# GpSimd waits for its row gathers to land after every sixth one, in the batch loop of an attention and expert kernel

**Profiler page.** The page is one execution under the profiler, slowest core; times in us unless marked ns, Lnnn a source line. Parts: engine busy times, 40 slices in busy tenths (PEclk is TensorE's granted clock), DMA queues, the critical chain, the costliest instruction groups (busy, mean ns, idle before and its releaser), DMA issues.

```text
span 1678.2 us, 30725 instructions
## 1 busy us (share of the span) xinstructions
PE 1592.5 (95%) x9092; PEld 732.2 (44%) x9092; DVE 1494.7 (89%) x4205; ACT 1438.7 (86%) x2787; POOL 1104.1 (66%) x1009
## 2 busy tenths in 40 slices
PE   7999999999979998999999999979999999999998
PEld 6742222222222222222222222222222899988887
DVE  6887789999979998999999999979997787868777
ACT  5689999999988998999999999979999777844342
POOL 3204567777787787777777777877775633366654
PEclk9999999999999999999999999999999999999999
DMA  5621211212212111212112121111311465434233
GB/s 191 246 78 58 64 39 51 61 51 60 60 43 61 51 52 50 61 49 61 54 56 60 51 59 50 46 49 45 97 46 29 140 209 184 153 120 126 85 104 113
DMA packets 79354, 136.89 MB, mean 82 GB/s; under 512 B 22512, under 2 KB 44912, under 8 KB 79216
## 3 DMA queue, kind: packets, MB, share of 16 engines
q0 software_dynamic: 31744, 69.27, 14.7%
q1 hardware_dynamic: 47472, 65.93, 11.9%
HBM read 95.24 MB, written 39.85 MB: 80 GB/s over the span
## 4 chain that ended last, share of the span: by engine, by line
DVE 29%; PE 28%; ACT 26%; issue 7%; DMA 3%; POOL 1%; SPq 0%; POOLq 0%; DVEq 0%; ACTq 0%
PE ps L908 16%; ACT arena L1056 16%; DVE arena L1301 15%; ACT arena L1104 8%; PE ps L870 8%; PE ps L882 3%; DVE arena L1445 2%; DMA arena<-kv_rows,gidx 2%; DVE arena L1475 2%; DVE arena L1465 1%; DVE idx L1432 1%; DVE smax L1456 1%; DVE top L1425 1%; DVE arena L1431 1%; DVE arena L1450 1%
## 5 line engine op out<-in xcount | busy, mean ns | idle before, releaser
L703 POOL DMA_INDIRECT arena<-kv_rows,gidx x800 | 875.8, 1095 | 350.8 <-issue 219.0
L870 PE MATMUL ps<-arena,w2t 128*64 128x512 f32 x4096 | 923.3, 599 | 38.7 <-DVE arena L1301 35.0
L1104 ACT ACTIVATE arena<-ps,b 128x1024 f32<-128x1024 f32 x512 | 769.6, 1544 | 29.0 <-PE ps L870 28.6
L870 PEld LDWEIGHTS ps<-arena,w2t 128*64 128x64 f32 x4096 | 279.0, 137 | 674.6 <-issue 535.3
L1056 ACT ACTIVATE arena<-ps,h_now 128x256 f32<-128x256 f32 x864 | 449.3, 891 | 0.0
L1056 ACT ACTIVATE arena<-ps,arena 128x256 f32<-128x256 f32 x756 | 413.9, 989 | 0.0
L1301 DVE TENSOR_SCALAR arena<-h_now 128x256 f32<-128x256 f32 x1184 | 371.0, 370 | 19.2 <-PE ps L870 19.0
L1301 DVE TENSOR_SCALAR arena<-arena 128x256 f32<-128x256 f32 x1184 | 370.7, 371 | 11.0 <-PE ps L870 10.7
L882 PE MATMUL ps<-arena,w3win 128*32 128x512 f32 x2048 | 247.2, 600 | 12.7 <-ACT arena L1104 12.7
L882 PEld LDWEIGHTS ps<-arena,w3win 128*32 128x32 f32 x2048 | 53.6, 109 | 196.7 <-issue 148.1
L671 POOL DMA_INDIRECT slot_inputs<-xstage,istage x64 | 81.2, 1268 | 83.9 <-issue 58.0
(11 more groups left out here) (156 smaller groups left out, 2077.9 us busy)
## 6 DMA issues: line engine op xcount, KB each, us to landing
arena<-kv_rows,gidx POOLq DMA_INDIRECT x800
slot_inputs<-arena SPq DMA_DIRECT2D x16, 640.0 KB, 3.9
arena<-slot_inputs SPq DMA_DIRECT2D x40, 256.0 KB, 3.2
slot_outputs<-arena SPq DMA_DIRECT2D x40, 256.0 KB, 2.3
arena<-in_L_attn_x_dram SPq DMA_DIRECT2D x16, 256.0 KB, 3.0
xn_rows<-arena SPq DMA_DIRECT2D x16, 256.0 KB, 3.8
xstage<-xn_rows SPq DMA_DIRECT2D x16, 256.0 KB
arena<-in_L_attn_x_dram SPq DMA_DIRECT2D x8, 512.0 KB, 4.0
```

The costliest lines, as they stand in the source:

```text
L703: pool.indirect_dma_start(out=kvg[:, h, r, :], out_offset=None, in_=kv_dram, in_offset=bass.IndirectOffsetOnAxis(ap=gidx[:, h, r:r + 1], a ...
L870: last = nc.tensor.matmul(ps_l2(n)[v * G2:(v + 1) * G2, u, :], w2t[:, :], r1[:, n % R1, 4 * u + 2 * v:4 * u + 2 * v + 2, :], start=True, s ...
L1104: nc.scalar.activation(r2[:, n % R2, :].rearrange("p (u n) -> p u n", u=2), ps_l2(n), ACT.Relu, bias=b2[:, 0:1]).then_inc(r2_done, 1)
```

**Timings so far.**

| what | value |
|---|---|
| time, median of 3 (lowest, highest) | 1683.08 us (1679.29, 1691.34) |
| the profiled execution: its time, its span | 1679.98 us, 1678.2 us |
| TensorE busy | 1592.5 us (95%) |
| VectorE busy | 1494.7 us (89%) |
| ScalarE busy | 1438.7 us (86%) |
| GpSimd busy | 1104.1 us (66%), 800 gathers of it 875.8 us |
| granted TensorE clock | 0.993 |
| queue of GpSimd's indirect DMAs | 31744 packets, 69.27 MB, 14.7% of 16 engines |

**Task.**

```python
# x: (16, 256, 256); xn = layernorm(x), normalized once more inside the attention
h = jnp.einsum('bsd,fd->bsf', xn, W1)                            # F = 128
pair = jax.nn.relu(h[:, :, None, :] - h[:, None, :, :] + b1)     # every pair of 256 x 256 tokens
pair = jax.nn.relu(jnp.einsum('bijf,gf->bijg', pair, W2) + b2)   # G = 64
sim = jnp.einsum('bijg,og->bijo', pair, W3)[..., 0] + b3[0]
sim = sim.at[:, diag, diag].set(0.0)
_, top_idx = jax.lax.top_k(sim, 25)                              # 25 of 256 keys for each query
...
# softmax attention of 32 heads of 2 over those 25 keys only
scores = jnp.einsum('bhid,bhjd->bhij', q, k) / math.sqrt(2) + mask
attn = jax.nn.softmax(scores, axis=-1)
ao = jnp.einsum('bhij,bhjd->bhid', attn, v)
out = ao @ Wout.T + bout
...
x = x + attention(xn) + (routed experts + shared mlp)(xn)
```

**Modification.** Before the gathers with r = 6, 12, 18 and 24 of a tile, after the pacing wait, GpSimd also waits until the r gathers of this tile that were issued so far have all landed. It applies to the 28 tiles of the batch loop whose gathers are paced (batches 0 to 13), so to 112 places; the last four tiles have `paced` = 0 and are left as they are.

```diff
@@ -395,6 +395,7 @@
         ROWS_AHEAD = 2
         LAG = 3
         GATHER_AT = 9
+        IN_A_ROW = 6
         PREP = 2 * CT
         SM = JC + 1
         SLOTS_S = NCH * SM
@@ -698,6 +699,8 @@
                 for r in rows:
                     if r and r < paced:
                         pace(b, h * (ROW - TOPK) + r)
+                        if r % IN_A_ROW == 0:
+                            wait_alone(pool, "pool", gathered[h], b * (16 * TOPK) + 16 * r)
                     if r >= paced and t >= NT - 4:
                         hold(*gather_turn(t, r))
                     pool.indirect_dma_start(
```

**Estimate beforehand.** GpSimd's gather rate was taken to bound the batch loop. Added: 149 us for batches 1 to 11, 8 us each for 12 and 13, 5 us for batch 0, less 15 us; 1683 + 155 = 1838 us, range 1775 to 1885.

**Effect.** The edit cost 14.3% of the run time.

The kernel became slower: 1918.32 us (1914.72 to 1931.67) against 1682.45 us (1662.62 to 1697.16), a ratio of 1.143 with a 95% interval of 1.139 to 1.147, or 236 us. The forecast was 1838 us, at most 1885 us. Where ratios and differences are given for the experiments, runs of the kernel before that took over 1.5% more than its fastest run on that chip are left out.

A forecast was written before the change was run, and what follows sets the result against it.

The forecast's parts named there:

- GpSimd's gathers set the pace of a batch: Batch loop: GpSimd has no room, its gathers run back to back, and its gather rate sets the 76.4 us batch.
- Each wait costs 1.7 us: At each added wait, the next gather starts about 2.95 us after the previous start, not 1.26: some 1.7 us.
- Batches 0, 12 and 13 have room for part of their waits: Batch 0's first tile has slack, 12 and 13 have four GpSimd instructions fewer: 5 us and 8 us each counted.
- Slow gathers will fall into the waits and give 15 us back: Slow gathers colliding with VectorE's long operations sometimes fall into an added wait: about 15 us taken off.
- The clock stays as it is: The clock was claimed not to change with the added waits; no time was given to it.
- The way to the other side, a deep queue that makes some gathers long: At most six gathers in flight ends long ones and VectorE's 36.4 us of waits: about 1650 us; faster by over 1% 0.05.

**Why the prediction was wrong.**

The main cause of the 236 us is the draining itself: 112 times GpSimd waits until all gathers of the tile issued so far have landed, in a stream of gathers that has almost no room. GpSimd's gaps between gathers grew from 240.7 to 472.0 us in the batch loop, 231.3 us, and the span of the profiled execution by 242.6 us. With waits in the same 112 places on counts that were long reached, the kernel took 1692.5 us, a ratio of 1.010 (0.993 to 1.028) to the kernel before. The prediction named this mechanism and gave it 155 us, so its steps are judged one by one.

- **GpSimd's gathers set the pace of a batch: right.** Of the 240.7 us of gaps in the loop before, 744 of 0.30 us make up 223.2 us, so waits for other engines left only 17.5 us. Leaving out the loop's 44 scatters and their staging in the kernel before brought 17 us, of the 69 us that the scatters take with their gaps. So GpSimd led by little, but a change that adds waiting to GpSimd needs no more than that.
- **Each wait costs 1.7 us: too small, and the first step that failed.** It is 2.07 us (231.3 / 112). The flight was read well, 2.65 us from start to landing in the row used and 2.52 us at a drain. The part behind the landing was not: the prediction put the usual 0.30 us between instructions there, and the trace shows 0.82 us between the landing and the next gather. With the drains kept and the pacing taken out it was 0.81 to 0.82 us at all 112 of them, and the flight 2.62 us on average. That 0.30 us is a gap with the next instruction waiting for nothing; after a wait that really holds, more time passes. The restart alone would add 0.5 us to each wait; part of it is offset, since the gather ahead of a drain took 1.05 us on average there and not 0.95. Over 112 drains the step is 41 us short (231.3 - 112 x 1.7).
- **Batches 0, 12 and 13 have room for part of their waits: mostly wrong.** The sum took 21 us for their 24 waits, 20 us less than 24 x 1.7 us. By the starts of their gathers batch 0 grew by 12.9 us and batches 12 and 13 by 35.5 us. The gaps of the three grew by 43.0 us, 1.79 us for each drain where the other 88 cost 2.14 us each, so the room was some 8 us. Batches 12 and 13 have no scatters, but all that the pacing held their gathers back in the kernel before came to some 6 us beyond the 0.30 us gaps.
- **Slow gathers will fall into the waits and give 15 us back: wrong in sign.** What gathers took beyond 0.95 us rose from 98.5 to 114.2 us, while the scatters fell by 4.3 us. Together with the 15 us taken off this is 26 us. The four terms, 41 + 20 + 15 + 11 = 87 us, are what lies between the forecast 155 us and the 242.6 us of the two profiles.
- **The clock stays as it is: wrong, but this cost next to nothing.** TensorE's mean granted clock in the batch loop fell from 0.99 to 0.91, a mean between its levels of 2.4 and 1.2 GHz, as its idle time behind VectorE's relu rows rose from 35.0 to 241.2 us. A matmul of the first product took 621 ns on average instead of 599. But this is not what held GpSimd: with the pacing waits taken out, so that TensorE could hold back no gather, the kernel with the drains took 1911.7 us, a ratio of 1.140 (1.132 to 1.147) beside 1.143.
- **The way to the other side, a deep queue that makes some gathers long: not what made them long.** With at most six in flight, what the gathers took beyond 0.95 us rose instead, and VectorE's waits for them grew from 36.4 to 297.9 us. In the traces the long gathers go with VectorE's relu rows.

The last point can be read from the kernel before. In its timeline a gather of 7.16 us starts ahead of 25 relu rows and ends with them:

```profile
1066.41 7.16 POOL L703 DMA_INDIRECT arena<-kv_rows,gidx  x1 [0.30 <-issue]
1066.80 1.41 DVE L1301 TENSOR_SCALAR arena<-arena 128x256 f32<-128x256 f32 x5
1068.11 5.34 DVE L1301 TENSOR_SCALAR arena<-h_now 128x256 f32<-128x256 f32 x20
1073.37 1.82 DVE L1465 TENSOR_TENSOR arena<-arena 128x1600 f32<-128x1600 f32 x1
```

It ends at 1073.57 us, 0.12 us after the rows' last at 1073.45 us. The gathers at 459.95 us (7.16 us) and 614.46 us (5.32 us) also end 0.12 us behind the last relu row of their stretch, the first at 467.11 against 466.99, the second at 619.78 against 619.66. The Trainium skill, page "SBUF — State Buffer", section "A bandwidth-pool intuition that's wrong (but worth ruling out)", says that a DMA issued by GpSimd waits until VectorE has let go of the port that they share, and then some 115 ns. These three gathers agree with it, at 0.12 us, and the one at 1066.41 us is over while VectorE's folding operation at 1073.37 us, which has two inputs, still runs. But the hold does not always end there: the longest gather in the loop of the changed kernel, from 245.57 us on, lasted 5.72 us, across such a folding operation (248.65 us, 1.81 us long), and ended 0.30 us behind the second relu row after it. In the kernel with 224 drains all 20 gathers of 5 us or more ended in the same way. Why the hold goes on there is open.

What the gathers themselves take is the second, smaller part of what drains do to the time. With 56 drains the gathers overran by 72.8 us in all, with 112 by 114.2 us, with 224 by 161.0 us, and with 112 and no scatters in the loop by 156.8 us, while a drain cost 2.01, 2.07 and 2.09 us of gap at 56, 112 and 224. So the times (1764, 1918 and 2208 us) rise more steeply than the number of drains, though each drain costs nearly the same gap. That VectorE's dense rows after a late weighing hold the gathers is read from the timelines. No run changed VectorE's rows alone, so that cause is argued and not shown by a run, and why the overruns are lowest at 56 drains stays open.

**What to carry to other kernels.**

Before adding a wait to an engine, add up its instructions and gaps over the stretch: GpSimd, 66% busy, with 0.30 us of idle between its instructions, was nearly full, and of 112 waits at some 2.1 us all but a few microseconds landed on the end. Price a drain as the flight of the last transfer plus the restart behind the landing, here 3.34 us from start to start instead of 1.26, and not as the flight plus the usual gap. By the timelines VectorE, once stalled, came back with dense rows, and gathers among them took longer: a new stall also moves such collisions. Leave room in the range for that, on the dear side too.

**What the runs showed of the hardware.**

- The start after a landing took longer than an ordinary issue: 0.81 to 0.82 us from the landing to the next gather, where instructions of GpSimd that wait for nothing stand 0.30 us apart. Over 112 drains without pacing the whole gap was 2.39 us on average.
- The flight of one gather of 128 rows of 512 bytes was 2.65 and 4.41 us from the start of its instruction in two rows of the kernel before, 2.52 and 3.34 us in two rows of the kernel after, and 2.62 us on average (2.38 to 4.64) ahead of the 112 drains without pacing. The Trainium skill, page "DMA: Bandwidth & Descriptors", section "Anatomy of one DMA — SWDGE (gpsimd) path", puts a DMA issued by GpSimd at some 2.0 us and its bytes over 436 GB/s; for 65,536 bytes this would be an estimate of 2.15 us, and the measured flights are longer, by 0.5 us on average.
- A single gather lasted across 25 relu rows of VectorE, 7.16 us instead of 0.95, where these followed each other without a gap (0.27 us for each). Where the relu rows were looser, 12 in 3.79 us from 732.84 us on in the kernel before, the gathers between them took 0.95 to 1.06 us.
